# Mixer stage of an audio tower: B broadcast by one fp32r matmul from high and low parts, the sum over states two states behind with three product buffers

### Which function is being tuned?

```python
xi, z = split(x @ in_w.T)                        # 256 channels each
xi = silu(causal_conv4(xi) + conv_b)
dt, Bc, Cc = split(xi @ xproj_w.T, [8, 24])      # 8, 16 and 16 columns
delta = softplus(dt @ dt_w.T + dt_b)
deltaA = exp(delta[..., None] * -exp(A_log))     # 16 states for each channel
dBx = delta[..., None] * Bc[:, :, None, :] * xi[..., None]
h = 0
for t in range(L):                               # L = 256
    h = deltaA[t] * h + dBx[t]
    y[t] = (h * Cc[t]).sum(over the 16 states)
out = ((y + xi * D) * silu(z)) @ out_w.T
# both directions joined: fusion matmul, residual, layer norm with gain and bias, residual
```

### Which lines change?

The broadcast takes B as a high part in fp32r (rows 0 to 31 of `rows`) and a low part, the rest (rows 32 to 47), against a stacked identity, in one matmul over 48 rows. ScalarE makes the high part beside its copy of the projection, VectorE the low part by a subtraction (`low`). The single-precision copy of the projection (x40) has one buffer in place of two. The sum over states runs two states behind in place of one (LAG), and the product has three buffers (NHC), with `buf` naming the buffer. The first step of the polynomial goes from GpSimd to ScalarE, the others are dealt out over more states, and several entries of the tables move. The weights' product Wc lies in the place of outw, and the norm's buffer ln is one in place of two.

```diff
@@ -591,7 +591,7 @@
     S, CH, K, RANK = 16, 2, 4, 8
     BC = 2 * S
     XR = BC + RANK
-    NDA, NHS, NHC = 3, 4, 2
+    NDA, NHS, NHC, LAG = 3, 4, 3, 2
     PART = 4
     PARTS = S // PART
     SMALL = 1.0 / 64
...
-        Wc = m.sb("Wc", [P, 2, CH, P])
+        eye = m.sb("eye_s", [BC + S, S])
+        eyer = m.sb("eye_r", [BC + S, S], F32R)
+        Wc = outw[:, :, :].rearrange("p d (c e) -> p d c e", c=CH)
         xs = [m.sb(f"xs{d}", [P, CH, TOK]) for d in range(2)]
         zs = [m.sb(f"zs{d}", [P, CH, TOK]) for d in range(2)]
-        x40 = [m.sb(f"x40_{d}", [XR, TOK]) for d in range(2)]
+        x40 = m.sb("x40", [XR, TOK])
+        rows = [m.sb(f"rows{d}", [BC + S, TOK], F32R) for d in range(2)]
         rv = m.sb("rv", [P, CH, TOK])
         eu = m.sb("eu", [P, CH, TOK])
         lw = m.sb("lw", [P, CH, TOK])
         pp = m.sb("pp", [P, CH, TOK])
         small = m.sb("small", [P, CH, TOK])
         edge = m.sb("edge", [P, 1])
+        third = m.sb("third", [P, 1])
         dl = [m.sb(f"dl{d}", [P, CH, TOK]) for d in range(2)]
...
@@ -651,11 +654,11 @@
         block = ctx.enter_context(nc.Block())
 
 
-        PE_AT = {"conv00": 0, "conv01": 1, "conv10": 3, "conv11": 4, "xproj": 5, "dt": 6, "z": 8, "out0": 11, "out1": 12,
+        PE_AT = {"conv00": 0, "conv01": 1, "conv10": 3, "conv11": 4, "xproj": 6, "dt": 7, "z": 9, "out0": 11, "out1": 12,
                  "turn": 14, "back": 13}
-        ACT_AT = {"apply1": 4, "silu": 5, "x40": 7, "softplus": 8, "log": 9, "zs": 10, "apply2": 12, "copy": 13, "store": 15}
-        DVE_AT = {"post": 1, "blend": 12, "stats1": 15, "shift1": 1, "stats2": 6, "shift2": 9}
-        POOL_AT = {"gate": 2, "gain": 3, "root2": 6, "poly": 8, "delta": 12}
+        ACT_AT = {"apply1": 4, "silu": 7, "x40": 8, "softplus": 9, "log": 10, "zs": 11, "apply2": 12, "copy": 13, "store": 15}
+        DVE_AT = {"post": 3, "low": 8, "blend": 13, "stats1": 15, "shift1": 1, "stats2": 6, "shift2": 9}
+        POOL_AT = {"gate": 4, "gain": 2, "root2": 6, "poly": 8, "delta": 13, "du": 14}
 
         def drive(eng, prologue, unit, epilogue):
 
@@ -670,6 +673,10 @@
             unit(TILES - 1, 1, False, True)
             epilogue()
 
+        def buf(u, n):
+
+            return n % NHC if n < S - 1 else 1
+
         def tile_cols(T):
             return bass.ds(T * TOK, TOK)
 
...
@@ -725,20 +733,16 @@
                     ins = nc.gpsimd.tensor_tensor(cw[:, d, :, k, :], cw[:, d, :, k, :], x_half, ALU.mult)
             ins.then_inc(s["taps_ready"], 1)
 
-            TERMS = ((-0.25, 1.0 / 3), (1.0, -0.5), (1.0, 1.0))
-
-            def poly(v, i):
-
-                if i == 0:
-                    pool.wait_ge(s["exp_u"], v + 1)
-                    if not isinstance(v, int) or v >= 1:
-                        pool.wait_ge(s["log1p_done"], v)
-                else:
-                    pool.wait_ge(s["poly_chain"], 6 * v + 2 * i)
+            TERMS = (None, (1.0, -0.5), (1.0, 1.0))
+
+            def poly_add(v, i):
+
+                pool.wait_ge(s["poly_chain"], 6 * v + 2 * i)
                 apart(pool)
-                x = eu if i == 0 else pp
-                nc.gpsimd.tensor_scalar(pp[:, :, :], x[:, :, :], *TERMS[i], ALU.mult, ALU.add
+                nc.gpsimd.tensor_scalar(pp[:, :, :], pp[:, :, :], *TERMS[i], ALU.mult, ALU.add
                                         ).then_inc(s["poly_chain"], 1)
+
+            def poly_times(v, i):
                 pool.wait_ge(s["poly_chain"], 6 * v + 2 * i + 1)
                 apart(pool)
                 nc.gpsimd.tensor_tensor(pp[:, :, :], pp[:, :, :], eu[:, :, :], ALU.mult
@@ -748,10 +752,13 @@
                 pool.wait_ge(s["log1p_done"], v + 1)
                 if not isinstance(v, int) or v >= 2:
                     pool.wait_ge(s["dA_ready"], S * (v - 1))
-                    pool.wait_ge(s["dbx_ready"], S * (v - 1))
                 nc.gpsimd.tensor_tensor(dl[d][:, :, :], rv[:, :, :], lw[:, :, :], ALU.add
                                         ).then_inc(s["delta_ready"], 1)
+
+            def delta_u(v, d):
                 pool.wait_ge(s["delta_ready"], v + 1)
+                if not isinstance(v, int) or v >= 2:
+                    pool.wait_ge(s["dbx_ready"], S * (v - 1))
                 nc.gpsimd.tensor_tensor(du[d][:, :, :], dl[d][:, :, :], xs[d][:, :, :], ALU.mult
                                         ).then_inc(s["du_ready"], 1)
 
...
@@ -781,16 +788,20 @@
                 pool.wait_ge(s["state_ready"], step + 1)
                 if n % PART == 0:
                     pool.wait_ge(s[f"c_loaded{n // PART}"], 16 * (u + 1))
-                if not isinstance(u, int) or step >= NHC:
-                    pool.wait_ge(s["y_step"], CH * (step - NHC + 1))
+                gap = {0: 4, 1: 2, 2: 4, S - 1: 2}.get(n, NHC)
+                if not isinstance(u, int) or u > 0 or n >= NHC:
+                    pool.wait_ge(s["y_step"], CH * (step - gap + 1))
                 c_row = Cs[n // PART][:, n % PART, :].unsqueeze(1).to_broadcast([P, CH, TOK])
-                nc.gpsimd.tensor_tensor(hc[n % NHC][:, :, :], hs[n % NHS][:, :, :], c_row, ALU.mult
+                nc.gpsimd.tensor_tensor(hc[buf(u, n)][:, :, :], hs[n % NHS][:, :, :], c_row, ALU.mult
                                         ).then_inc(s["hc_ready"], 1)
 
             def prologue():
                 for i in range(3):
-                    poly(0, i)
+                    if i > 0:
+                        poly_add(0, i)
+                    poly_times(0, i)
                 delta(0, 0)
+                delta_u(0, 0)
 
             def unit(T, d, has_next, has_prev):
                 u = 2 * T + d
@@ -804,10 +815,19 @@
                         gain(T - 1)
                     if has_prev and d == 1 and n == POOL_AT["root2"]:
                         root(T - 1, 1)
-                    if has_next and POOL_AT["poly"] <= n < POOL_AT["poly"] + 3:
-                        poly(u + 1, n - POOL_AT["poly"])
+                    if has_next and n == POOL_AT["poly"]:
+                        poly_times(u + 1, 0)
+                    if has_next and n == POOL_AT["poly"] + 1:
+                        poly_add(u + 1, 1)
+                    if has_next and n == POOL_AT["poly"] + 2:
+                        poly_times(u + 1, 1)
+                    if has_next and n == POOL_AT["poly"] + 3:
+                        poly_add(u + 1, 2)
+                        poly_times(u + 1, 2)
                     if has_next and n == POOL_AT["delta"]:
                         delta(u + 1, 1 - d)
+                    if has_next and n == POOL_AT["du"]:
+                        delta_u(u + 1, 1 - d)
 
             def epilogue():
                 gate(2 * TILES - 1, 1)
@@ -862,18 +882,18 @@
                 mm.then_inc(s["xproj_done"], 1)
 
             def dt(v, d):
-                pe.wait_ge(s["x40_ready"], v + 1)
+                pe.wait_ge(s["high_ready"], v + 1)
                 for c in range(CH):
-                    mm = nc.tensor.matmul(PI[c][:, :], dtw[:, d, c * P:(c + 1) * P], x40[d][:, :],
+                    mm = nc.tensor.matmul(PI[c][:, :], dtw[:, d, c * P:(c + 1) * P], x40[:, :],
                                           start=True, stop=True)
                 mm.then_inc(s["dt_done"], 1)
 
             def bcast(u, d, n):
                 if n == 0:
-                    pe.wait_ge(s["x40_ready"], u + 1)
+                    pe.wait_ge(s["rows_ready"], u + 1)
                 if not isinstance(u, int) or S * u + n - 1 > 0:
                     pe.wait_ge(s["dbx_ready"], S * u + n - 1)
-                nc.tensor.matmul(Bb[n % 2][:, :], eye[:, n:n + 1].to_broadcast([S, P]), x40[d][0:S, :], start=True, stop=True
+                nc.tensor.matmul(Bb[n % 2][:, :], eyer[:, n:n + 1].to_broadcast([BC + S, P]), rows[d][:, :], start=True, stop=True
                                  ).then_inc(s["bcast_done"], 1)
 
             def ysum(u, n):
@@ -881,7 +901,7 @@
                 if n == 0 and (not isinstance(u, int) or u >= 1):
                     pe.wait_ge(s["post_done"], u)
                 for c in range(CH):
-                    nc.tensor.matmul(PY[c][:, :], ident[:, :], hc[n % NHC][:, c, :], start=(n == 0), stop=(n == S - 1)
+                    nc.tensor.matmul(PY[c][:, :], ident[:, :], hc[buf(u, n)][:, c, :], start=(n == 0), stop=(n == S - 1)
                                      ).then_inc(s["y_step"], 1)
 
             def tail_out(T, last, d):
@@ -910,13 +930,14 @@
                 else:
                     pe.wait_ge(s["zs_ready"], 2 * T + 5)
                 for j in range(SUB):
-                    mm = nc.tensor.transpose(PI[0][:, j * P:(j + 1) * P], ln[1][:, j, :], ident[:, :])
+                    mm = nc.tensor.transpose(PI[0][:, j * P:(j + 1) * P], ln[:, j, :], ident[:, :])
                 mm.then_inc(s["x_turned"], 1)
 
             def prologue():
                 for c in range(CH):
                     for half in range(2):
                         conv(0, 0, c, 0, None, half)
```

(69 more changed lines are left out.)

### Where does the old version spend its time?

How to read it: one execution, slowest core, us unless ns; L and a number is a source line. 1 busy time by engine, 2 the same in 40 slices (tenths; PEclk the granted TensorE clock), 3 DMA queues, 4 the chain that set the end, 5 groups by cost and what they waited for, 6 DMA issues and landing times. The chain is left out here.

```text
span 3834.5 us, 43838 instructions
## 1 busy us (share of the span) xinstructions
PE 3381.5 (88%) x12415; PEld 1808.2 (47%) x12415; DVE 2354.0 (61%) x3903; ACT 1717.6 (45%) x2989; POOL 1925.0 (50%) x1461
## 2 busy tenths in 40 slices
PE   8788886499899999999868999899999968999999
PEld 3334443233233333333334555455655546777777
DVE  1688887388787888788844222244444456666665
ACT  0355553355445545544423444344444434554544
POOL 0698885378777877777740000011111124555555
PEclk9899998698888899888869999899999989999999
DMA  1000000111111111111113122000000010000000
GB/s 28 0 9 5 8 4 0 68 67 55 56 45 67 55 55 57 53 55 55 45 46 68 27 39 44 16 1 1 0 0 0 1 54 21 4 4 4 4 4 6
DMA packets 31286, 108.15 MB, mean 28 GB/s; under 512 B 4568, under 2 KB 9304, under 8 KB 22576
## 3 DMA queue, kind: packets, MB, share of 16 engines
q1 hardware_dynamic: 31152, 106.52, 9.3%
HBM read 103.75 MB, written 2.75 MB: 28 GB/s over the span
## 5 line engine op out<-in xcount | busy, mean ns | idle before, releaser
L787 POOL TENSOR_TENSOR hc<-hs,Cs 128x1024 f32<-128x1024 f32 x256 | 616.6, 2415 | 272.8 <-DVE hs L1136 165.0
L884 PE MATMUL PY<-hc,ident 128*128 128x512 f32 x1024 | 577.3, 692 | 86.2 <-POOL hc L787 81.1
L1136 DVE TENSOR_TENSOR_SCAN hs<-dA,dbx 128x1024 f32<-128x1024 f32 x256 | 585.4, 2287 | 28.2 <-ACT dA L1031 4.6
L2138 POOL TENSOR_TENSOR x_hl<-x_hf,x_hh 128x512 fp32r<-128x512 f32 x272 | 350.9, 1291 | 359.7 <-ACT x_hh L2277 359.1
L1031 ACT ACTIVATE dA<-dl,negA 128x510 f32<-128x510 f32 x512 | 334.5, 710 | 319.0 <-DVE hs L1136 278.9
L1127 DVE TENSOR_TENSOR dbx<-du,Bb 128x1024 f32<-128x1024 f32 x256 | 314.6, 1229 | 155.9 <-PE Bb L876 135.3
L884 PEld LDWEIGHTS PY<-hc,ident 128*128 128x128 f32 x1024 | 202.6, 213 | 419.1 <-issue 256.6
L876 PE MATMUL Bb<-x,eye_s 16*128 16x512 f32 x512 | 318.4, 704 | 9.2 <-DVE dbx L1127 9.2
L1724 POOL TENSOR_TENSOR mixn<-mix,ri 128x256 f32<-128x256 f32 x128 | 79.0, 617 | 474.6 <-DVE ri L1973 474.6
L2385 DVE TENSOR_TENSOR x_hx<-x_s,xP 128x512 f32<-128x512 f32 x256 | 175.7, 686 | 222.2 <-PE xP L2198 169.5
L2270 ACT ACTIVATE x_s<-xP 128x512 f32<-128x512 f32 x272 | 162.2, 596 | 293.2 <-PE xP L2189 292.5
(11 more groups left out here) (279 smaller groups left out, 6887.8 us busy)
## 6 DMA issues: line engine op xcount, KB each, us to landing
Cs<-state_out_rows SPq DMA_DIRECT2D x64, 1024.0 KB, 4.7
wb<-token_weights SPq DMA_DIRECT2D x8, 2048.0 KB, 15.1
x_raw<-in_x_w SPq DMA_DIRECT2D x24, 272.0 KB, 2.8
w<-in_tok_w SPq DMA_DIRECT2D x16, 192.0 KB, 2.5
wb<-in_e_w SPq DMA_DIRECT2D x1, 2048.0 KB, 7.6
e_w<-in_e_w SPq DMA_DIRECT2D x1, 2048.0 KB, 13.2
out<-R SPq DMA_DIRECT2D x8, 256.0 KB, 2.0
xin<-in_x SPq DMA_DIRECT2D x1, 1280.0 KB
```

The lines of the kernel that those rows point to most:

```text
L787: nc.gpsimd.tensor_tensor(hc[n % NHC][:, :, :], hs[n % NHS][:, :, :], c_row, ALU.mult).then_inc(s["hc_ready"], 1)
L884: nc.tensor.matmul(PY[c][:, :], ident[:, :], hc[n % NHC][:, c, :], start=(n == 0), stop=(n == S - 1)).then_inc(s["y_step"], 1)
L1136: nc.vector.tensor_tensor_scan(order(d, flat(hs[n % NHS])), order(d, flat(dA[d][n % NDA])), order(d, flat(dbx)), 0.0, ALU.mult, ALU.add).t ...
L2138: nc.gpsimd.tensor_tensor(hl[c % 2][:, :], hf[c % 2][:, :], hh[c % 2][:, :], ALU.subtract).then_inc(s["hidden_split"], 1)
```

### How fast was the old version?

| | |
|---|---|
| time, median of three runs | 3,843.76 us (3,839.61 to 3,846.86) |
| profiled execution | 3,836.26 us, span 3,834.5 us |
| busy over the span: TensorE, VectorE, ScalarE, GpSimd | 88%, 61%, 45%, 50% |
| steps of the mixer: first and last GpSimd product | 753.1 us, 1,944.4 us |
| TensorE busy at 1200-1300, 1300-1400, 1400-1500 us | 96.26, 93.97, 90.98 us |
| VectorE busy in the same | 83.24, 85.41, 84.13 us |
| ScalarE busy in the same | 47.24, 62.06, 47.62 us |
| GpSimd busy in the same | 72.66, 79.35, 84.04 us |
| granted TensorE clock in the same (1 is full) | 0.90, 0.91, 0.88 |

### Faster or slower?

Run time went down by 1.1%.

The changed kernel takes 3,797.06 us (median; 3,796.11 to 3,805.07) against 3,841.69 us of the kernel before beside it (3,829.51 to 3,846.86): a ratio of 0.9893, 95% interval 0.9866 to 0.992. The forecast was 3,752 us. Its direction held and the time lies within its range, but the gain is 45 us where about 90 were forecast.

A forecast was written before the change was run, and what follows sets the result against it. TensorE set the pace before; VectorE would after the change, at 3.89 us a step. Waits of 120 us mostly go, less 10 us of subtractions and 20 us of reappearing waits: about 90 us gained, 3,752 us, range 3,700 to 3,805.

The forecast's parts named there:

- 120 us of waits for the broadcast: VectorE's waits in the mixer before the product dbx for the broadcast of B: 120 us over 256 steps, mostly to go.
- 20 us for waits that reappear at the unit boundary: Allowance of 20 us in the mixer for later blend, delta and du, and the chain of projection, copy and dt.
- 10 us for the subtractions: VectorE in the mixer: 16 added subtractions for the low parts, an estimated 10 us.
- The price of a broadcast: TensorE in the mixer: one fp32r matmul of 0.40 us a step, taking 53 us from TensorE in the 300 us read.
- VectorE was to become the limit: Mixer: VectorE sets the pace at 3.89 us a step, 252.8 us of work against TensorE's about 228.
- TensorE's wait for GpSimd's product: TensorE's queue before the sums: 18.6 us in the 300 us read, to be taken out from in front of the broadcast.
- the one-pass broadcast: TensorE in the mixer: one fp32r matmul replaces two passes costing 79.2 us in the 300 us read, taking off 53.
- the second state with its third buffer: Mixer: summing two states behind takes the wait for GpSimd's product out from in front of the broadcast; no separate size.
- The rival by the clock: Less loaded TensorE at low clock: 5.0 us a step, mixer 85 us more, 3,929 in all; slower had chance 0.06.

### Why the gain came out at half of the forecast

**The main cause.** The change moved post, which takes a unit's finished sum out of PSUM on VectorE, from behind step 1 to behind step 3 of the next unit, while the sum went only one state further back. TensorE's program holds the sum of state 0 behind the broadcast for step 3 and ahead of the broadcast for step 4; the sum waits for post, and post comes after VectorE's step 3. So when post is done VectorE needs a broadcast that stands behind a sum. At each of the 15 boundaries between units TensorE was idle for about 10 us (152.4 us in all) and VectorE then waited (4.66 us and 2.34 us in the unit read from the timeline). With post back behind step 1, and nothing else changed, the mixer's 256 steps (below: the steps, from the first scan to the last) took 1,074.0 us in place of 1,173.5, and behind step 2 they took 1,112.9. In the kernel before, where the sum runs one state behind, the same shift by one place (1 to 2) cost 107.5 us of the steps and made the time 2.69% longer. A second place has a cost too: with post behind step 2, the product du made one step earlier on GpSimd took the steps from 1,112.9 to 1,073.7 us. What that would give with post behind step 1 or 3 stays open.

**The step of the forecast that failed.** The forecast took 120 us of waits for the broadcast as gone, less 20 us for waits that reappear at the unit boundary and 10 us for the subtractions. It named blend, delta, du and the chain of projection, copy and dt for the 20 us, and did not ask where post had moved, although the diff shows 1 becoming 3. So it put the cost of post's new place at nothing, and that measured 99.5 us. VectorE's wait for broadcasts over the mixer, which was mostly to go, was 135.3 us before and 121.3 after. The other terms were sized well: with post back behind step 1 the wait for broadcasts over the steps is 10.4 us, the wait for du 21.0, and the subtractions take 0.68 us each, about 11 us. The price of a broadcast was too low, 0.52 us where 0.40 was forecast, but this is on TensorE, which was no longer the limit.

**What held.** VectorE was to become the limit, and it is once post is back behind step 1: over the steps it is busy for 991 of 1,076 us. With that, the steps were 117.2 us shorter than in the kernel before, more than the 90 us of the forecast, though not by the parts that it named, as the next paragraph shows. TensorE's wait for GpSimd's product did fall, from 18.6 to 7.0 us in 300.

**What was credited wrongly.** The forecast gave the gain to the one-pass broadcast and to the second state with its third buffer. With the sum one state behind, two buffers and post behind step 1 the steps took 1,074.4 us, against 1,074.0 with two states and three buffers, so the second state is worth 0.4 us, nothing that can be told. In the kernel with one state, the broadcast in two passes instead of one cost 24.4 us more. With two passes kept, putting all the old tables of places back (post stays behind step 1) cost another 80.0 us, and putting back the old polynomial alone 16.3. The forecast read the tables as costs at the boundary only; taken together, their new places are the largest gain in the change. What each entry gives stays open, and so does what the one-pass broadcast would give with the old tables.

**The rival by the clock.** The forecast held it unlikely that a less loaded TensorE would run at the lower clock so often that the kernel gets slower, but allowed that it eats part of the gain. It did, behind the stalls: after the idle 10.66 us a sum took 3.75 us in place of 1.98, at a granted clock of 0.50 in the 8 us behind it, which is 1.2 of 2.4 GHz, and of 1.00 in the 8 us from 1,337. The durations say the same: a convolution of four records took 3.77 us in the first stretch and 1.97 us at 1,336.93. An estimate of its share is about 2 us of VectorE's wait of 4.66: 3.75 - 1.98 for the sum and 0.79 - 0.50 for the broadcast behind it. The windows view (us, busy of TensorE and its instructions, granted clock, DMA share, GB/s) of the changed kernel:

```profile
1326.50:1334.50 8.00, 7.92 (x9) 0.50 0.00 0
1337.00:1345.00 8.00, 8.00 (x18) 1.00 0.00 0
```

The runs speak against a cause of its own: over the steps the granted clock was 0.84 in the changed kernel, and 0.92 with post behind step 1, although TensorE is busy for less of the time there than in the kernel before (83% against 93%), where it was 0.88. The Trainium skill, page "TensorE: Matmul & The Clock Gate", section "HAM oscillation — how this bites in real kernels", says that idle gaps between bursts send the clock down and that the next burst starts slow; the trace agrees with its 3.75 us behind 10.66 us of idleness.

**How much of the 45 us is the change.** In the two profiled executions 17.7 us are the steps and 26.4 us an earlier end of the front stage, which the change does not touch; the time between that end and the first scan and the time behind the last scan give back 3.9. In the later comparisons the kernel before, unchanged, had medians of 3,814.5, 3,822.3 and 3,815.2 us. So the ratio of 0.9893 probably says too much, and the steps, 1.5% shorter, are the surer reading. That the time fell within the forecast's range is luck as far as this pair of profiles tells: with the front stage ending as late as in the kernel before, 3,796.1 us would have been about 3,822, above the range.

### What carries over to other kernels?

When a table of places moves, write down for each in-order engine what stands behind the instruction that will wait, and whether the engine it waits for needs that very thing first: in the changed kernel one place was worth 60 us and two were worth 100. The wait that a change takes away is a measure of its gain only if the change adds no wait to the same queue; look for the consumer that hands a buffer back (post) as carefully as for the producer. And compare the length of the stage that was changed, not the time of the whole program alone: other stages can move by more than the change does.

### What did the hardware show?

The front stage's first matmuls ran at either of two speeds, and the moment of the rise differed from run to run of the same code (the kernels differ in the mixer only). Fourteen records of the embedding (seven taps, two passes) took 12.15 us at first and 6.18 us later. In the profile of the kernel before the change came at the eighth tile, after 110 us, in the changed kernel's at the fourth, at 55 us, and in the two profiles where the changed kernel has post behind step 2 or 1 at none of the eight. The stage's last copy started between 667.2 and 701.0 us in the ten profiles of this study. TensorE, from the timeline of the changed kernel:

```profile
41.10 12.15 PE L228 MATMUL PC<-xin,ew 80*128 80x512 f32 x14
...
54.89 6.18 PE L228 MATMUL PC<-xin,ew 80*128 80x512 f32 x14
```

The granted clock of the profile does not show it: in the kernel before the stretch from 60 to 80 us has a granted clock of 1.00 while the taps took 12.15 us.

```profile
60.00:80.00 20.00, 20.00 (x31) 1.00 0.00 1
```

The Trainium skill, page "TensorE: Matmul & The Clock Gate", section "Seeing it yourself", warns that recorded clock events have been seen to be unreliable on this chip; this trace agrees. What sets the moment of the rise no run here shows.

VectorE's predicated copy of 128x1024 elements took 1.29 us in the changed kernel's prologue, where no GpSimd instruction ran beside it, and 3.00 us beside two GpSimd products, the second of which took 3.41 us, against a median of 2.36. Over its 16 executions the copy took from 1.29 to 3.06 us. Both are seen side by side in one kernel; no run takes GpSimd's work away to test it. The timeline of the changed kernel:

```profile
718.99 1.29 DVE L1144 COPY_PREDICATED lw<-small,pp 128x1024 f32<-128x1024 int32 x1 [17.20 <-POOL pp L748]
...
1297.77 3.00 DVE L1144 COPY_PREDICATED lw<-small,pp 128x1024 f32<-128x1024 int32 x1
1299.53 3.41 POOL L795 TENSOR_TENSOR hc<-hs,Cs 128x1024 f32<-128x1024 f32 x1
```
